# A chunked linear-attention stage rebuilt per 128-token tile, with every gate projection inside its loop

## The edit

Rotation tables become relative to the start of a tile and hold the decay; the decay multiplications of v, y and the scores' mask go, and a state is carried from tile to tile by a matmul with a 128x128 matrix `carry` (rotation and decay by one tile). The scan over chunks is replaced by prefix sums inside the state matmul, for which VB holds copies of a chunk's values in all later blocks. V for the block-diagonal VX is projected a second time, chunk by chunk and head group by head group, straight into the layout that four copies then spread. Q is copied once by ScalarE and spread by four DMAs. GpSimd centres x for groups 2 to 7, ScalarE copies Y out, and all gates are projected at the end of their group.

```diff
+            "carry": carry.reshape(P, P),          # in constants(); mask is 0/1, qdec, vdec, decay go
 ...
+            def spread_q(g):                       # sync engine
+                sp.wait_ge(qt_ready, g + 1)
 ...
+                for q in range(NG):
+                    rows = slice(L * q, L * q + L)
+                    sp.dma_start(QG[rows, b, q, :], QT[rows, b, :]).then_inc(qg_loaded[b], 16)
 ...
             def spread_v(g):                       # ScalarE
-                for m in chunks:
-                    for j in range(NJ):
-                        act.copy(VX[L * j:L * j + L, b, m::NJ, :, D * j:D * j + D],
-                                 src[L * m:L * m + L, :, :, D * j:D * j + D]).then_inc(vx_ready, 1)
+                for j in range(NJ):
+                    rows = slice(L * j, L * j + L)
+                    act.copy(VX[rows, b, :, j, :], pH[rows, GW:2 * GW].rearrange("p (k e) -> p k e", e=D))\
+                        .then_inc(vx_ready, 1)
 ...
-                for q in range(NG):
-                    rows = slice(L * q, L * q + L)
-                    act.copy(QG[rows, g % 2, q, :], pR[rows, 0:GW]).then_inc(qg_ready, 1)
+                act.copy(QT[:, g % 2, :], pK[:, 0:GW]).then_inc(qt_ready, 1)
 ...
+                act.copy(Y[:, GW * g:GW * g + GW], pY[:, 0:GW]).then_inc(y_ready, 1)
 ...
+            def states(n):                         # VectorE, a tile at a time; the scan goes
+                dve.tensor_tensor(SC[:, n % 4], pR[:, 0:BLOCKS * L].rearrange("p (k e) -> p k e", e=L),
+                                  const["kmask"][:, None, :].to_broadcast([C, BLOCKS, L]), ALU.mult)\
                     .then_inc(states_ready, 1)
 ...
-            dve.tensor_copy(DEC[:], const["decay"][:, None, :].to_broadcast([C, L, SLOTS])).then_inc(mod_step, 1)
 ...
-                pe.matmul(pQ[n % 2][:, 0:3 * C], HT[:, g, P * i:P * i + P], Wqkv[:], start=True, stop=True)\
+                pe.matmul(pQ[n % 2][:, 0:2 * C], tokens, Wqkv[:, 0:2 * C], start=True, stop=True)
+                pe.matmul(pQ[n % 2][:, 2 * C:3 * C], tokens, Wqkv[:, 2 * C:3 * C], start=True, stop=True)\
                     .then_inc(qkv_psum, 1)
 ...
+            def project_heads_v(g):                # TensorE
+                values = Wqkv[:, 2 * C:3 * C].rearrange("c (q j e) -> c j q e", q=NG, j=NJ)
+                for k in range(NC):
+                    for j in range(NJ):
+                        ins = pe.matmul(pH[L * j:L * j + L, GW + L * k:GW + L * k + L], HT[:, g, L * k:L * k + L],
+                                        values[:, j], start=True, stop=True, skip_group_check=True)
 ...
+            def chunk_states(g, i):
+                for q in range(NG):
+                    ch = slice(L * q, L * q + L)
+                    pe.matmul(pR[ch, L:BLOCKS * L], QK[:, b, i, C + L * q:C + L * q + L], VB[:, b, :, i, ch],
+                              start=True, stop=False, skip_group_check=True)
+                pe.matmul(pR[:, 0:BLOCKS * L], const["carry"],
+                          SC[:, (n - 1) % 4, NJ:BLOCKS, :].to_broadcast([C, BLOCKS, L]),
+                          start=False, stop=True, skip_group_check=True).then_inc(kv_psum, 1)
 ...
+                        ins = pe.matmul(pY[L * q:L * q + L, L * k:L * k + L], SC[:, n % 4, m, :],
                                         QG[:, b, q, L * k:L * k + L], start=False, stop=True, skip_group_check=True)
 ...
             for g in range(GROUPS):                # TensorE's order in the loop
                 scores(g, 0)
+                if g + 1 < GROUPS:
+                    transpose_qk(g + 1)
 ...
+                scores(g, 1)
+                if g + 1 < GROUPS:
+                    project_heads_v(g + 1)
+                chunk_states(g, 0)
 ...
                 times_v(g, 0)
                 if g + 2 < GROUPS:
                     project_qkv(g + 2, 0)
+                chunk_states(g, 1)
                 times_v(g, 1)
                 if g + 2 < GROUPS:
                     project_qkv(g + 2, 1)
+                times_states(g, 0)
                 times_states(g, 1)
+                project_gate(g)
                 if g + 3 < GROUPS:
                     transpose_x(g + 3)
 ...
-            late_gate(EARLY)
-            late_gate(EARLY + 1)
```

More of the change, by code:

```diff
@@ L41 @@
 ROUND = 12582912.0
-WIDTHS = dict(ident=P, ropec=TILES * 2 * D, ropes=TILES * 2 * D, mask=P, qdec=L, vdec=H, jmask=NJ, kmask=L,
-              decay=SLOTS, heads=P)
+WIDTHS = dict(ident=P, ropec=2 * C, ropes=2 * C, carry=P, mask=L, kmask=L, jmask=NJ, heads=P)
 AT, _n = {}, 0
@@ new lines, in constants, with frame @@
+    growth = gamma[:, None] * step[None, :]
+    p = np.arange(P)
+    def frame(fn, sign):
+        return fn(p[:, None] * freq[None, :])[:, None, :] * growth[None] ** (sign * p[:, None, None])
+    def table(first, second):
+        return np.stack([first, second], axis=2).reshape(P, C)
+    cq, sq, ck, sk = frame(np.cos, 1.0), frame(np.sin, 1.0), frame(np.cos, -1.0), frame(np.sin, -1.0)
+    scale = D ** -0.5
+    carry = np.zeros((H, 2, D // 2, H, 2, D // 2))
+    for h in range(H):
+        for i in range(D // 2):
+            cos, sin, by = np.cos(P * freq[i]), np.sin(P * freq[i]), growth[h, i] ** P
+            carry[h, 0, i, h, 0, i] = carry[h, 1, i, h, 1, i] = by * cos
+            carry[h, 1, i, h, 0, i] = by * sin
+            carry[h, 0, i, h, 1, i] = -by * sin
@@ L72, in constants @@
     head_of = p // D
-    j, s = p // L, p % L
-    head = NJ * np.arange(NG)[None, :] + j[:, None]
-    mask = (pos[None, None, :] >= s[:, None, None]) * gamma[head][:, :, None] ** (-float(L)) * D ** -0.5
     c = {
         "ident": np.eye(P),
[L79 to L83, removed]
+        "ropec": np.concatenate([scale * table(cq, cq), table(ck, ck)], axis=1),
@@ L84, in constants @@
+        "ropes": np.concatenate([scale * table(-sq, sq), table(-sk, sk)], axis=1),
+        "carry": carry.reshape(P, P),
+        "mask": np.arange(L)[None, :] >= (p % L)[:, None],
+        "kmask": (head_of % NJ)[:, None] == (np.arange(L) // D)[None, :],
         "jmask": (head_of % NJ)[:, None] == np.arange(NJ)[None, :],
-        "kmask": ((head_of % NJ)[:, None] == (pos // D)[None, :]) * D ** -0.5,
-        "decay": np.where(np.arange(SLOTS)[None, :] == 0, 0.0, gamma[head_of][:, None] ** float(L)),
@@ L143, in build @@
         VD = sb("VD", [P, 2, GT, C])
+        QT = sb("QT", [C, 2, GW])
         QG = sb("QG", [C, 2, NG, GW])
         KX = sb("KX", [C, 2, NC, NJ, L])
-        VX = sb("VX", [P, 2, NC, NG, L])
-        VB = sb("VB", [P, 2, GT, NJ, C])
+        VX = sb("VX", [P, 2, NC * NG, NJ, D])
+        VB = sb("VB", [P, 2, NJ, GT, C])
         AM = sb("AM", [P, 3, NJ * P])
-        KV = sb("KV", [C, 2, L, SLOTS])
-        SC = sb("SC", [C, 2, L, SLOTS])
-        DEC = sb("DEC", [C, L, SLOTS])
+        SC = sb("SC", [C, 4, BLOCKS, L])
         Y = sb("Y", [C, T])
@@ L273, in spread_v @@
                 if g >= 2:
-                    sp.wait_ge(kv_psum, g - 1)
+                    sp.wait_ge(kv_psum, GT * (g - 1))
                 for m in range(NJ):
                     rows = slice(L * m, L * m + L)
-                    sp.dma_start(VB[rows, b, :, m, :], VD[rows, b, :, :]).then_inc(vb_loaded[b], 16)
+                    sp.dma_start(VB[rows, b, m:NJ].rearrange("p k i c -> p k (i c)"),
+                                 VD[rows, b].rearrange("p i c -> p (i c)")[:, None, :].to_broadcast([L, NJ - m, GW]))\
+                        .then_inc(vb_loaded[b], 16)
+            def spread_q(g):
+                b = g % 2
+                sp.wait_ge(qt_ready, g + 1)
+                if g == 0:
+                    sp.wait_ge(qg_zeroed, 1)
+                if g >= 2:
+                    sp.wait_ge(y_psum, g - 1)
+                for q in range(NG):
+                    rows = slice(L * q, L * q + L)
+                    sp.dma_start(QG[rows, b, q, :], QT[rows, b, :]).then_inc(qg_loaded[b], 16)
+            spread_q(0)
             sp.wait_ge(vb_zeroed, 1)
-            for g in range(GROUPS):
-                spread_v(g)
+            prefix_v(0)
+            for g in range(1, GROUPS):
+                spread_q(g)
+                prefix_v(g)
             for g in range(GROUPS - 1):
@@ L305, in ln1_root, with center @@
                 pool.tensor_tensor(rs1[:, t], ve1[:, t], expo[:], ALU.pow).then_inc(ln1_rstd, 1)
+            def center(g):
+                pool.wait_ge(ln1_rstd, g + 1)
+                pool.wait_ge(ht_psum, g - 1)
+                for i in range(GT):
+                    n = GT * g + i
+                    pool.tensor_scalar(XN[:, g % 2, i, :], X[:, n, :], mv1[:, n, 0:1], rs1[:, n:n + 1],
+                                       ALU.subtract, ALU.mult).then_inc(xn_ready, 1)
             def ln2_root(g):
@@ L377, in _ @@
             pool.tensor_tensor(grs[:], gve[:], expo[:, 0:1], ALU.pow).then_inc(gn_rstd, 1)
-            for g in range(EARLY, GROUPS):
-                gate_y(g)
+            gate_y(GROUPS - 1)
```

(23 more changed lines are left out.)

238 lines of the change are left out of this document (87 added, 151 removed).

## The computation

```python
sa, ca, ga, sb, cb, gb = (silu(c) @ wmod).reshape(1, 6, 1, -1)   # by its six parts; ga, gb kept 0.25 away from 0
h = layernorm(x) * (1 + ca) + sa
q, k, v = heads(h @ w_qkv.T)                     # 16 heads of 8
q, k = rope_xpos(q, k)                           # rotation by position, q scaled up, k down by position
s = (q @ k.T) * 8 ** -0.5 * gamma[head] ** (t - s)   # causal: 0 where s > t
y = s @ v
yn = groupnorm(y, over all tokens of a head) * gn_weight + gn_bias
x = x + ga * ((silu(h @ w_gated.T) * yn) @ w_proj.T)
h = layernorm(x) * (1 + cb) + sb
x = x + gb * (int8_matmul(quantize(h), weight_q) * scales + bias)
```

## Where the time went without the edit

| | |
|---|---|
| median of three runs | 110.37 us (109.28 to 110.42) |
| profiled execution, span | 108.2 us |
| TensorE busy | 86.8 us, 80% |
| VectorE busy | 84.0 us, 78% |
| ScalarE busy | 80.0 us, 74% |
| GpSimd busy | 51.9 us, 48% |
| TensorE, 58 to 66 us | 7.99 of 8 us busy |
| ScalarE, 58 to 66 us | 7.49 of 8 us busy |

### One profiled run, no edit

How to read it: one execution, slowest core, us unless ns; L and a number is a source line. 1 busy time by engine, 2 the same in 40 slices (tenths; PEclk the granted TensorE clock), 3 DMA queues, 4 the chain that set the end, 5 groups by cost and what they waited for, 6 DMA issues and landing times.

```text
span 108.2 us, 4058 instructions
## 1 busy us (share of the span) xinstructions
PE 86.8 (80%) x1550; PEld 69.1 (64%) x1550; DVE 84.0 (78%) x290; ACT 80.0 (74%) x254; POOL 51.9 (48%) x86
## 2 busy tenths in 40 slices
PE   6948757995995799969979999882998999375780
PEld 6944435655944795937947959771978997142560
DVE  5559899699689448998999969574353999997760
ACT  4021699997799499999999999998033679998950
POOL 8624825034422602263298528100048799987800
PEclk9999999999999759999999999999999999955559
DMA  1889311101001000110100201000000000111133
GB/s 49 183 277 331 80 44 33 28 0 39 15 0 30 24 0 6 30 25 0 30 24 12 52 6 30 25 6 0 6 0 0 0 6 0 48 51 48 48 97 97
DMA packets 8819, 4.82 MB, mean 45 GB/s; under 512 B 1377, under 2 KB 8545, under 8 KB 8801
## 3 DMA queue, kind: packets, MB, share of 16 engines
q1 hardware_dynamic: 8800, 4.58, 15.6%
HBM read 2.47 MB, written 1.05 MB: 33 GB/s over the span
## 4 chain that ended last, share of the span: by engine, by line
DVE 25%; PE 20%; issue 20%; ACT 19%; POOL 5%; DMA 4%; SPq 2%; DVEq 0%; ACTq 0%; POOLq 0%
ACT VX L449 10%; PE pA L938 5%; PE pQ L880 5%; DMA K<-consts 4%; ACT KX L436 4%; PE pY L949 3%; DVE T L592 3%; DVE st L753 2%; DVE ZC L768 2%; ACT QG L460 2%; POOL H L392 2%; DVE SC L630 1%; ACT SG L423 1%; DVE VD L604 1%; DVE mv L757 1%
## 5 line engine op out<-in xcount | busy, mean ns | idle before, releaser
L449 ACT COPY VX<-VD 32x64 f32<-32x64 f32 x128 | 30.9, 241 | 3.7 <-DVE VD L604 0.8
L319 POOL TENSOR_TENSOR QK<-T 128x256 f32<-128x256 f32 x16 | 11.8, 737 | 23.3 <-DVE T L592 23.3
L938 PE MATMUL pA<-QG,KX 128*128 128x128 f32 x128 | 18.0, 288 | 1.7 <-ACT KX L436 1.2
L938 PEld LDWEIGHTS pA<-QG,KX 128*128 128x128 f32 x128 | 16.4, 201 | 2.4 <-issue 2.4
L880 PE MATMUL pQ<-Wqkv,HT 128*128 128x384 f32 x32 | 14.1, 528 | 1.7 <-DMA Wg<-wgate 1.7
L638 DVE TENSOR_TENSOR AM<-pA,K 128x512 f32<-128x512 f32 x16 | 10.9, 680 | 4.9 <-PE pA L938 4.9
L436 ACT ACTIVATE KX<-pK,K 128x256 f32<-128x256 f32 x32 | 12.6, 476 | 0.2
L460 ACT COPY QG<-pR 32x256 f32<-32x256 f32 x28 | 10.1, 362 | 2.0 <-PE pR L912 1.4
L949 PEld LDWEIGHTS pY<-AM,VX 128*32 128x32 f32 x512 | 6.1, 114 | 8.3 <-issue 3.5
L949 PE MATMUL pY<-AM,VX 128*32 128x32 f32 x512 | 7.6, 200 | 3.9 <-ACT VX L449 2.2
L959 PE MATMUL pY<-QG,SC 128*32 128x32 f32 x512 | 10.0, 227 | 0.0
(11 more groups left out here) (128 smaller groups left out, 201.2 us busy)
## 6 DMA issues: line engine op xcount, KB each, us to landing
X<-x SPq DMA_DIRECT2D x8, 128.0 KB, 4.2
VB<-VD SPq DMA_DIRECT2D x32, 32.0 KB, 1.9
out<-OUT SPq DMA_DIRECT2D x7, 128.0 KB, 1.8
K<-consts SPq DMA_DIRECT2D x1, 430.5 KB, 4.6
Wmod<-wmod SPq DMA_DIRECT2D x1, 256.0 KB, 4.4
Wqkv<-wqkv SPq DMA_DIRECT2D x1, 192.0 KB, 3.4
Wmod<-wmod SPq DMA_DIRECT2D x1, 128.0 KB, 2.3
out<-OUT SPq DMA_DIRECT2D x2, 64.0 KB, 1.7
```

Of the source, the lines that this page charges most:

```text
L319: pool.tensor_tensor(QK[:, g % 2, i, :], T1[:, n % 2, :], T2[:, n % 2, :], ALU.add)\
L449: act.copy(VX[L * j:L * j + L, b, m::NJ, :, D * j:D * j + D], src[L * m:L * m + L, :, :, D * j:D * j + D]).then_inc(vx_ready, 1)
L938: ins = pe.matmul(pA[n % 2][:, P * m:P * m + P], KX[:, b, NJ * i + m, :, :].rearrange("p j s -> p (j s)"), QG[:, b, :, t], start=True, sto ...
```

## A guess before measuring

TensorE was taken to limit late groups, ScalarE the others. First V product near 18.5 us, six groups at 8.1 and one of 5 gave 72 instead of 75.54 us; the end saved about 1: 107.0 us, range 102.5 to 111.5.

## On the chip

Slower: a run takes 8.6% more time than it did.

With the change the kernel takes 119.85 us (median of four runs, 118.64 to 120.01 us) where the kernel before took 110.4 us beside it (109.28 to 111.73 us). The ratio is 1.0863 with a 95% interval of 1.0767 to 1.096.

What follows compares the result with a forecast made beforehand.

Steps and rivals of the forecast that it cites:

- the first V product near 18.5 us: Start of the kernel: TensorE's first multiplication by V was to come near 18.5 us instead of 20.3 us.
- the build of DEC: Start, VectorE: the 1.1 us build of DEC before the first rotation was to go.
- The DMA hop: Loop: strongest way to slower; with carry and masking, Q's DMA hop stalls TensorE over 0.7 us a group, near 114 us.
- its period: Loop on TensorE: 7.9 to 8.5 us a group instead of 6.69, with six groups at 8.1 us in the sum.
- the gate: Loop on TensorE: one gate added per group, about 0.5 us.
- the head-wise V projection: Loop on TensorE: 64 small records added per group, 0.8 to 1.1 us.
- the state product: Loop on TensorE: contiguous columns were to take off up to 0.3 us per group.
- two carries: Loop on TensorE: two carry matmuls 160 wide added per group, about 0.6 us.
- the split of the projection: Loop on TensorE: 384-wide projections split into 256 and 128 were to save perhaps 0.2 us a tile.
- The short groups and the end: Last two groups, without projections: about 5 us; serial end (carry, state product, gate, copy of Y): about 1 us less.
- The sum itself: Whole kernel: last V product at 72 us instead of 75.54, about 1 us off the end, net about 3 us.
- Moving them saves nothing there: Behind the loop: the gates filled waits of the group norm, so moving them was to save nothing there.

## Looking back

### Why the prediction was wrong

The forecast was 107.0 us, faster by about 3 us; measured were 119.85 us, slower by 8.6%. The main cause is the start: of the 9.5 us by which the profiled span grew (108.2 to 117.7 us), 5.8 us lie ahead of the first product with V (26.12 us instead of 20.30). With the start alone repaired, by a new order of the first group, VectorE copies of its q instead of DMAs, and dummy matmuls, the kernel took 113.69 us (1.033 times the kernel before instead of 1.086 times, and the intervals do not overlap), and the first V product came at 19.95 us. The loop's added TensorE work and the stretch behind it make up the rest.

- **The step that failed: "the first V product near 18.5 us".** The forecast took 1.8 us off the start for the build of DEC that goes, 1.09 us on VectorE, and added nothing. The build was worth less than its length: from the first projection to the first rotation it was 1.28 us before, and 0.93 and 1.03 us in two kernels of the change at full clock. Two things were missing. First, the hop of q: four DMA issues of 0.6 us each, 3.8 us from the first issue to the last landing, with no earlier group to hide them. With the first group in a new order and all work ahead of them at full clock, the first scores started at 17.81 us with the DMAs and at 14.76 us with VectorE copies. Second, TensorE's clock: it was at its lower level, 1.2 GHz, for much of the start (mean granted clock 0.59 from 8 to 16 us), after idle times of 0.61 and 1.85 us. With the dummies alone all work ahead of them ran at full clock and the first scores started at 17.83 us instead of 20.48 us (15.65 us before the change). The dummies alone left the wait for q, the clock fell behind that wait, and the kernel took 119.17 us by the median (one run of four 116.61 us). The new order and the VectorE copies without the dummies took 115.56 us, so they are the larger part of the 6.2 us that all three gained. This step is 7.6 us of the miss of 12.9 us.
- **A suspect that the runs leave open: the order of the first group.** In the changed kernel ScalarE spreads V, which waits for the new projection, ahead of copying q. With that order alone changed the kernel took 118.53 us, 1.3 us less, but the clock in that profiled run was also full from 8 to 16 us. At equal clock q's copy came 1.3 us earlier in the new order, but one of its DMA issues took 1.86 us instead of 0.6 us, and the scores started at 17.81 us against 17.83 us. What the order adds to the VectorE copies was not tested.
- **The DMA hop was named as a way to slower, in the wrong place.** The forecast feared it in every group. From the second group on TensorE never waited for q in the changed kernel, because the DMAs are issued a group ahead (those of the second group from 23.05 us, its scores start at 30.87 us): its profile has one wait for QG, 4.01 us, in the first group. The Trainium skill (DMA: Bandwidth & Descriptors, Rules for kernel authors) says to issue a transfer early and wait for it late, so that its fixed part overlaps with work; the loop agrees, and the first group is the case without anything to overlap. The hop is not free either: the sync engine issues eight such DMAs a group, and as soon as TensorE got faster (copies in place of the second V projection; gates moved out) the wait for VB or QG grew from 0.18 us to about 1 us in late groups.
- **That TensorE would bind the loop was right; its period was mis-sized.** Forecast were 7.9 to 8.5 us, with 8.1 in the sum; six groups took 8.49 us each, with TensorE busy without a gap, where two late groups of the kernel before took 6.69 us. Term by term: the gate 0.5 forecast, 0.53 measured; the head-wise V projection 0.8 to 1.1, measured 0.64; the state product up to 0.3 less, measured 0.4 less (1.10 to 0.70 us); two carries 0.6, measured 0.93; the split of the projection 0.2 a tile less, measured nothing (0.85 us against 0.84). The block products of the state matmul were left out of the sum; they rose from 0.46 to 0.71 us a group. Six periods of 0.4 us more make 2.3 us of the miss.
- **The carry does not cost by its columns alone.** Cut from 160 to 32 columns, a carry fell only from 0.46 to 0.34 us, and the period from 8.5 to 8.26 us. That the period fell although VectorE's part of the chain from state to state got an instruction more also shows that the full groups were bound by TensorE's work and not by that chain.
- **The short groups and the end.** The period into the last group was put at 5 us and took 5.88 us, 0.9 us of the miss. The end was to lose 1 us; the stretch from the last V product to the output projection grew by 2.0 us in the profiled run. Of that up to 0.7 us is scatter: kernels with the same end took 7.31 to 8.04 us there. In the changed kernel the second state matmul, an idle 0.54 us for which the profile names no cause, and the gate, which stands ahead of the copy of Y, come in series.
- **The sum itself.** Taken as written it gives 2.5 us (3.5 less 1) and not 3, and 107.0 us takes off 3.4 us; this is 0.9 us of the miss.
- **The gates.** "Moving them saves nothing there" was too mild: with the four that the change moved put back behind the loop, and nothing else, the kernel took 117.38 us, with 0.3 to 0.5 us less in a group without a gate and 0.2 to 1.0 us less behind the last V product; 1 us of the difference of 2.5 us lies ahead of the first V product, which that edit does not touch. The four moved gates are thus the smaller part of the loss.

What stays open: why the kernel with the narrow carry, an earlier gate and VB's DMAs first lost 2.2 us to QG was read from its trace (QG's issues queue behind VB's, and two of these eight issues took 1.65 and 1.66 us) and not tested apart. Why some issues take so much longer than others, and why the clock falls in some runs of a kernel and not in others, no run shows.

### What to carry to other kernels

Price the first pass through a pipelined loop by itself: a hop through DMAs that costs no wait in the steady state is paid in full, in series, where nothing runs ahead of it, and the idle time that it leaves can be followed by a stretch at half clock. Work moved off a busy engine is worth only the distance to the next limit: here ScalarE and VectorE lost 42 us of work together, and TensorE, already without a gap in the late groups, got 12 us more. Taking the new states and leaving the spreads as engine copies, halved over two engines, with four gates behind the loop and the start repaired, gave 108.94 us, 1.2% below the kernel before (ratio 0.988, interval 0.985 to 0.992).

### What the runs showed of the hardware that was not expected

- A full-array matmul among column-tiled ones (128*32 in the rows) costs more than its columns. The carry took 0.46 us for 160 columns and 0.34 us for 32, so by the line through these two about 0.3 us of it do not depend on the columns (an estimate). The 256-wide and the 128-wide projection took 0.66 us together at the start, among full-array matmuls (12.66 to 13.32 us in the kernel with the repaired start), and 0.85 us in the loop behind the column-tiled V product. The cause was not separated.
- In these kernels half clock followed an idle time of TensorE, but not every one. Repairing one idle stretch of the start moved it from 8 to 16 us (mean granted clock 0.59) to 16 to 24 us (0.57), and with no long wait left it was 1.00 throughout the start. The kernel before kept full clock over an idle 1.75 us ahead of its first projection (8.50 us) and fell to 0.50 behind an idle 1.94 us (38 to 40 us). Two kernels that differ in four gates had the same wait in the first group: behind 2.54 us the clock fell (0.66 from 24 to 32 us), behind 2.53 us it stayed at 1.00. Three profiled runs had half clock at the output projection as well, which took 1.4 to 1.5 us more from its start to the end. What decides was not separated. The Trainium skill (TensorE: Matmul & The Clock Gate, What's actually happening) says that an idle array falls back to 1.2 GHz and that the moment of the change varies between runs of one kernel; the runs agree, with mean granted clocks of 0.908 to 0.936 and 119.37 to 116.61 us for one kernel, that with the dummies alone.
- An issue of the copies into QG (32 KB) holds its queue's engine for about 0.6 us whichever engine it is (median 592 ns on the sync engine, 613 ns on ScalarE). On ScalarE four of them, 2.5 us, pushed a norm back and made TensorE wait 2.53 us. Single issues take far longer: on the sync engine up to 1.87 us into QG and up to 1.80 us into VB, and in the changed kernel six of 64 took 0.99 to 1.42 us. Which ones was not tested.
